# Two decoder stages as one: the last cross-attention and the quantised feed-forward in units that pass through both

## The chip, the cores and the metric

The kernel runs on one core of a Trainium2 chip, as one program in one launch. Time is device time in microseconds (us) of one execution, as the median of three runs. A profile of one execution lists each engine's instructions: PE (matmuls; PEld are its weight loads), DVE, ACT, POOL, and the queue SP, which here only issues DMAs and waits. A q behind a name (SPq) marks an instruction of that queue itself.

## The reference

A decoder of two layers on x of shape (16, 256, 128) and a context of shape (16, 64, 96). Each sublayer is added to its input and normalised. The last two sublayers are these:

```python
def _L1_xattn_ref(modality1, modality2, ...):
    x1 = layernorm(modality1, ln1_g, ln1_b)
    x2 = layernorm(modality2, ln2_g, ln2_b)
    q, k, v = x1 @ Wq + bq, x2 @ Wk + bk, x2 @ Wv + bv
    attn = softmax(einsum('bqe,bke->bqk', q, k) * E ** -0.5)
    return einsum('bqk,bke->bqe', attn, v) @ Wo + bo
def _L1_ffn_ref(x, w_gate, w_up, w_down):
    gate = silu(_bitlinear(x, w_gate))
    return _bitlinear(gate * _bitlinear(x, w_up), w_down)
x = _layernorm(x + _L1_xattn_ref(x, ctx_768, ...))
x = _layernorm(x + _L1_ffn_ref(x, ...))
```

`_bitlinear` rounds each row of its input to whole steps of its largest absolute value divided by 127, and the weights to -1, 0 or 1 times their mean absolute value. The hidden width is 512.

## The kernel before

Six stages run one after the other, each with its own buffers and semaphores: a state-space layer (mb), a first cross-attention (xa), a routed feed-forward (ff, in `switch_stage`), self-attention (sa), the last cross-attention (xb, `xattn1_stage`) and the quantised feed-forward (qf, `quant_stage`). A stage reads x from DRAM, writes it back to DRAM, and ends with a barrier of all engines; POOL then clears the stage's semaphores, one instruction for each.

What the last two stages need of the context and the weights is computed ahead, by the class `Ahead`, inside ff: keys `kT`, values already multiplied by the output weights `vo`, and the three rounded weight matrices `wt` with their scales `wmean`. PE and ACT do this while POOL scatters the rows to their experts with 32 indirect DMAs.

In xb and in qf a unit is 512 rows of x: four tiles of 128 rows, each tile a partition for a row. There are eight units. Both stages are software pipelines of three parts, written as a loop over pairs of units (`three_deep`): at step u every engine works on part a of unit u, part b of unit u - 1 and part c of unit u - 2, in a fixed order of its own. In xb, part a is the inner norm (`istats`, `imv`, `irstd`, `xn`), four transposes by PE (`xT`), the affine step on ACT, and the query matmul (`qT`). Part b is scores, maximum, subtraction (DVE), exp (ACT), sum, reciprocal and weighting (DVE). Part c is the transposes of the weights (`pT`), the product with the values, the residual (`xb` is x plus the output bias, by POOL) and its norm. In qf, part a finds each row's scale and rounds x (`am`, `xr`, `xq`, all DVE) and turns it; part b is gate and up products, Silu on ACT, the product `hh` and its row maximum `ham`, and the rounding of the hidden tile (`hr`, `hq`, all DVE); part c turns the hidden tile (`tps`, `hqT`), multiplies by the down weights, and adds and normalises (`r`, `xo`). qf loads x twice, a second time into `xc` for the residual. A norm's power of -1/2 is taken by POOL (`power_of_var`). Rounding is done by adding and taking away the constant ROUND:

```python
V.tensor_scalar(hr[:, t, :], hh[:, t, :], hsc[:, t:t + 1], ROUND, ALU.mult, ALU.add)
V.tensor_scalar(hq[kb][:, t, :], hr[:, t, :], ROUND, 127.0, ALU.subtract, ALU.min)
```

## Time and profile before

| what | value |
| --- | --- |
| median of three runs | 1659.41 us (1650.18 to 1662.52) |
| the profiled execution's own time | 1659.4 us |
| its span, first to last instruction | 1657.5 us |
| busy in the span: PE, DVE, ACT, POOL | 1240.9, 1159.9, 816.3, 850.0 us |
| mean granted clock of PE | 0.857 of full speed |

Busy time is the sum of an engine's instructions; a share of the whole span says little here, since each stage has a limit of its own. The granted clock is given as a share of 2.4 GHz, and 0.5 is the lower of its two levels, 1.2 GHz. A row of a timeline is one instruction or a run of equal ones, with the idle time ahead of it in square brackets and what ended that.

### The profile page before, as it was taken

The numbers are of one execution on the slowest core, as the hardware profiler recorded it, in microseconds if no ns is written. First come the engines' busy times: TensorE is split into PE (matmuls) and PEld (weight loads), VectorE is DVE, ScalarE is ACT, GpSimd is POOL, SyncE is SP. The second block draws the span as 40 slices with busy tenths as digits, with TensorE's granted clock in tenths as the row PEclk, the third lists the DMA queues.
The fourth block names the chain that finished last, engine by engine and source line by source line (L and its number), as shares of the span: only waits on it lengthen the run. The fifth ranks groups of instructions, "written<-read, shape, count | busy, mean of one in ns | idle before, by whom it ended". The sixth has DMA issues, their size and how long they took to land. (4 is left out here: it accounts for less than half of the span.)

```text
span 1657.5 us, 24080 instructions
## 1 busy us (share of the span) xinstructions
PE 1240.9 (75%) x7417; PEld 712.7 (43%) x7444; DVE 1159.9 (70%) x2245; ACT 816.3 (49%) x1337; POOL 850.0 (51%) x891
## 2 busy tenths in 40 slices
PE   4789989989987489999544873599999994773333
PEld 1333444444433336666443773255555552441222
DVE  1699998999989147888542654466676762677886
ACT  3687678578662134444203662166666673222222
POOL 1688989889887004344325454756666621220000
PEclk9799999999989599999856997699999997556566
DMA  4131132132130300000183001000000001111111
GB/s 149 44 102 47 69 109 71 52 111 79 41 101 0 78 4 18 28 21 24 50 247 103 21 24 45 17 8 14 15 14 18 8 8 34 32 38 46 39 51 32
DMA packets 83110, 83.37 MB, mean 50 GB/s; under 512 B 9888, under 2 KB 71904, under 8 KB 82496
## 3 DMA queue, kind: packets, MB, share of 16 engines
q1 hardware_dynamic: 79552, 75.46, 14.7%
q0 software_dynamic: 2304, 4.79, 0.9%
q10 hardware_dynamic: 1152, 1.85, 0.3%
q8 instruction: 53, 0.87, 0.2%
q14 instruction: 49, 0.40, 0.1%
HBM read 63.85 MB, written 18.24 MB: 50 GB/s over the span
## 5 line engine op out<-in xcount | busy, mean ns | idle before, releaser
L655 POOL TENSOR_TENSOR mb_g<-mb_h,mb_crep 128x1024 f32<-128x1024 f32 x128 | 300.5, 2359 | 63.7 <-DVE mb_h L586 54.9
L586 DVE TENSOR_TENSOR_SCAN mb_h<-mb_dA,mb_dBx 128x1024 f32<-128x1024 f32 x128 | 291.5, 2278 | 9.2 <-issue 8.6
L349 PE MATMUL mb_yps<-mb_g,mb_ident 128*128 128x512 f32 x512 | 254.2, 621 | 28.2 <-POOL mb_g L655 28.2
L579 DVE TENSOR_TENSOR mb_dBx<-mb_du,mb_dBx 128x1024 f32<-128x1024 f32 x128 | 155.0, 1211 | 40.5 <-POOL mb_du L687 31.4
L459 ACT ACTIVATE mb_dA<-mb_dl,mb_a_neg 128x510 f32<-128x510 f32 x256 | 166.3, 710 | 24.2 <-DVE mb_h L586 23.9
L1886 DVE TENSOR_REDUCE sa_mx<-sa_mps 128x3 f32<-128x384 f32 x256 | 130.6, 552 | 54.6 <-PE sa_mps L1696 52.5
L1813 ACT ACTIVATE sa_p<-sa_sps 128x384 f32<-128x384 f32 x256 | 112.2, 493 | 95.8 <-PE sa_sps L1712 94.1
L349 PEld LDWEIGHTS mb_yps<-mb_g,mb_ident 128*128 128x128 f32 x512 | 98.7, 197 | 123.9 <-issue 71.0
L989 POOL TENSOR_TENSOR xa_e<-xa_e,xa_rc 128x1024 f32<-128x1024 f32 x32 | 60.2, 1901 | 113.7 <-DVE xa_rc L964 113.7
L336 PE MATMUL mb_dBx<-mb_bc,mb_sel 128*128 128x512 bf16 x234 | 74.0, 392 | 16.1 <-DVE mb_h L586 15.0
L157 POOL TENSOR_TENSOR qf_rstd<-qf_mv,qf_half_neg 128x4 f32<-128x4 f32 x8 | 8.1, 1007 | 145.1 <-DVE qf_mv L141 145.1
L369 PE MATMUL mb_wk<-mb_xnT,mb_w_tap 128*128 128x512 f32 x128 | 63.4, 621 | 1.8 <-ACT mb_xnT L465 0.9
L877 PEld LDWEIGHTS xa_ops<-xa_vp,xa_pT 128*128 128x128 f32 x512 | 60.5, 194 | 7.2 <-issue 7.2
L863 PE MATMUL xa_sps<-xa_kall,xa_xT 128*128 (+1 forms) x128 | 61.6, 606 | 1.0 <-ACT xa_xT L928 1.0
L336 PEld LDWEIGHTS mb_dBx<-mb_bc,mb_sel 128*128 128x128 bf16 x256 | 23.9, 100 | 88.0 <-issue 52.4
L877 PE MATMUL xa_ops<-xa_vp,xa_pT 128*128 128x128 f32 x512 | 60.5, 277 | 0.0
L916 ACT ACTIVATE xa_pT<-xa_tp 128x1024 f32<-128x1024 f32 x32 | 32.8, 1024 | 47.0 <-PE xa_tp L853 47.0
L1310 PE MATMUL ff_hps<-ff_xsT,ff_w1t 128*128 128x128 f32 x320 | 45.3, 289 | 13.9 <-DVE ff_hb L1463 13.9
L920 ACT ACTIVATE xa_e<-xa_e 128x1024 f32<-128x1024 f32 x32 | 33.8, 1057 | 43.1 <-DVE xa_e L957 43.1
L1521 POOL DMA_INDIRECT x_sorted<-ff_x,ff_slot x32 | 31.5, 984 | 40.2 <-DVE ff_ended L1440 30.9
L853 PE MATMUL xa_tp<-xa_ident,xa_e 128*128 128x128 f32 x256 | 35.8, 286 | 20.7 <-ACT xa_vp L925 12.4
L1696 PE MATMUL sa_mps<-sa_mask_q,sa_identb 128*128 128x256 bf16 x256 | 51.4, 283 | 0.0
(354 smaller groups left out, 2949.3 us busy)
## 6 DMA issues: line engine op xcount, KB each, us to landing
mb_crep<-mb_c_rows SPq DMA_DIRECT2D x64, 512.0 KB, 4.0
ff_w<-ff_w_w SPq DMA_DIRECT2D x2, 2048.0 KB, 12.5
x_sorted<-ff_xs SPq DMA_DIRECT2D x1, 2640.0 KB, 17.2
ff_xs<-x_sorted SPq DMA_DIRECT2D x10, 264.0 KB, 5.0
mb_xt<-x SPq DMA_DIRECT2D x8, 256.0 KB, 4.0
x<-mb_xo SPq DMA_DIRECT2D x8, 256.0 KB, 2.3
xa_xt<-x SPq DMA_DIRECT2D x16, 128.0 KB, 2.2
x<-xa_xo SPq DMA_DIRECT2D x16, 128.0 KB, 1.8
```

What stands on the lines that cost most here:

```text
L336: m = pe.matmul(dBx[S % RP][:, e, :], sel[:, 2 * i + e, :], bc[u % 2][:], start=True, stop=True)
L349: m = pe.matmul(yps[:], ident[:], g[S % R][:, e, :], start=False, stop=(i == Q - 1 and e == 1))
L369: m = pe.matmul(wk[:], w_tap[:, c, j * P:(j + 1) * P], xnT[:, :, c:c + T], start=(c == 0), stop=(c == DC - 1))
L459: a = A(dA[S % R][:, e, :, 1:], dl[j][:, :, 1:], ACT.Exp, scale=a_neg[:, j, 2 * i + e:2 * i + e + 1])
L579: V.tensor_tensor(dBx[S % RP][:], du[j][:].unsqueeze(1).broadcast_to([P, 2, N]), dBx[S % RP][:], ALU.mult).then_inc(dBx_done, 1)
L586: V.tensor_tensor_scan(h[S % R][:].rearrange("p e n -> p (e n)"), dA[S % R][:].rearrange("p e b t -> p (e b t)"), dBx[S % RP][:].rearrange ...
L655: G.tensor_tensor(g[S % R][:], h[S % R][:], crep[:, 2 * i:2 * i + 2, :], ALU.mult).then_inc(g_done, 1)
L863: m = pe.matmul(sps[q][:, 8 * c:8 * c + 8, :], xT[:, q * P:(q + 1) * P], kall[:, ub, 8 * c:8 * c + 8, :], start=True, stop=True)
L877: m = pe.matmul(ops[:, q * D:(q + 1) * D], pT[q][:, a, :], vp[k][:, a, :], start=(a == 0), stop=(a == PAIRS - 1))
L989: nc.gpsimd.tensor_tensor(e[kb][q][:], e[kb][q][:], rc[:, q, :].unsqueeze(2).broadcast_to([P, NH, S]), ALU.mult).then_inc(pool_b.sem, pool ...
L1813: A(p[q % 2][:, h % 4, :], sps[h % 2][:, 0:3 * P], ACT.Exp).then_inc(exp_done, 1)
L1886: V.tensor_reduce(mx[:, h, :], mps[(NH * u + h) % MR][:, 0:3 * P].rearrange("p (b k) -> p b k", k=P), axis=AX.X, op=ALU.max).then_inc(max_ ...
```

## The change

The two stages become one, `tail_stage`, with the prefix tl. A unit of 512 rows passes through both sublayers; x between them stays in SBUF (`x5`, four buffers) and is neither stored nor loaded. At step v the engines work on units v (cross-attention), v - 1 (scales and rounding of x), v - 2 (gate, up, hidden) and v - 3 (down product and last norm), and v + 1 (load, statistics, transposes). The code is written out for every step, with no hardware loop.

The inner norm is no longer applied to x. PE turns x itself, and the scores of a row are (x . kk) times that row's `irstd`, plus `c0`: `Ahead` computes `kk` (keys times query weights and the norm's gain, with the mean over the columns taken off) and `c0` (what bias and shift add) for all 1024 keys, by seven more matmuls in ff and three more loads.

Work moves between engines: the rounding product `hr` goes from DVE to ACT, `hq`, the rounding product of x (`grow_x`) and the weighting of the exponentials (`weights`) to POOL, and both outer norms are applied by ACT as scale and shift (`norm5`, `norm7`), for which DVE computes a shift. The core of the diff (prefix and buffers left out):

```diff
+        half = [slice(0, 512), slice(512, 1024)]
+        pe.matmul(banks[0][:, 0:1], self.wq[:], self.g1b1[:, 1:2], start=True, stop=True).then_inc(self.k_mm, 1)
+        pe.matmul(banks[1][:], self.wqT[:], self.kT[:, half[0]], start=True, stop=True).then_inc(self.k_mm, 1)
+        pe.wait_ge(self.k_ev, 1)
+        pe.matmul(banks[0][:], self.wqT[:], self.kT[:, half[1]], start=True, stop=True).then_inc(self.k_mm, 1)
+        pe.wait_ge(self.k_ev, 2)
+        pe.matmul(banks[1][:], self.ones[:], self.kraw[:, half[0]], start=True, stop=True).then_inc(self.k_mm, 1)
+        pe.wait_ge(self.k_ev, 3)
+        pe.matmul(banks[0][:], self.ones[:], self.kraw[:, half[1]], start=True, stop=True).then_inc(self.k_mm, 1)
+        pe.wait_ge(self.k_dve, 2)
+        pe.matmul(banks[1][:], self.cvb[:], self.kT[:, half[0]], start=True, stop=True).then_inc(self.k_mm, 1)
+        pe.wait_ge(self.k_dve, 3)
+        pe.matmul(banks[0][:], self.cvb[:], self.kT[:, half[1]], start=True, stop=True).then_inc(self.k_mm, 1)
+        pe.wait_ge(self.k_ev, 5)
...
+    def vector_keys(self, dve, banks):
+        V = self.nc.vector
+        dve.wait_ge(self.k_ev, 1)
+        V.tensor_scalar(self.cvb[:], self.ones[:], self.cv[:, 0:1], None, ALU.mult).then_inc(self.k_dve, 1)
+        for c in range(2):
+            half = slice(512 * c, 512 * (c + 1))
+            dve.wait_ge(self.k_mm, c + 4)
+            dve.wait_ge(self.k_ev, c + 2)
+            V.scalar_tensor_tensor(self.kk[:, half], banks[1 - c][:], -1.0 / P, self.kraw[:, half], ALU.mult,
+                                   ALU.add).then_inc(self.k_dve, 1)
...
+            ahead.vector_keys(dve, xps)
...
+            def load(u):
+                past(sp, r5_done, u - R3 + 1)
+                sp.dma_start(x4[u % R3][:], x_in[u]).then_inc(x_ld[u % R3], 16)
+            load(0)
             for dst, src in loads:
                 sp.dma_start(dst[:], src).then_inc(w_ld, 16)
-
-            sp_c.begin(sp)
-
-            def load(u, k):
-
-                wait(sp, pool_a, "xb", u - 2)
-                wait(sp, dve_a, "xn", u - 2)
-                sp.dma_start(xt[k][:], x_in[u]).then_inc(x_ld[k], 16)
-
-            def store(u):
-                wait(sp, dve_c, "xo", u)
-                sp.dma_start(x_out[u], xo[:]).then_inc(st, 16)
-                sp.wait_ge(st, 16 * u + 16)
-                sp.sem_inc(sp_c.sem, sp_c.step("stored"))
-            loads_ahead(sp, U, load, store)
+            load(1)
+            load(2)
+            for v in range(U + 3):
+                if v + R3 < U:
+                    load(v + R3)
+                if unit(v - 3):
+                    sp.wait_ge(xo_done, v - 2)
+                    sp.dma_start(x_out[v - 3], xo[(v - 3) % 2][:]).then_inc(st[(v - 3) % 2], 16)
+            for k in range(2):
+                sp.wait_ge(st[k], 16 * (U // 2))
...
+            def turn_h(u, half):
+                pe.wait_ge(hq_done, NT * u + 2 * half + 2)
+                if half == 0:
+                    past(pe, xqT_ev, min(u + 2, U))
+                else:
+                    pe.wait_ge(hT_ev, 2 * u + 1)
...
+            def down(u):
+                past(pe, r7_done, u)
+                for t in range(NT):
+                    pe.wait_ge(hT_ev, 2 * u + t // 2 + 1)
+                    for c in range(FC):
+                        m = pe.matmul(dps[:, t, :], hqT[u % 2][:, t, c * P:(c + 1) * P], wt[:, 2, c * P:(c + 1) * P],
+                                      start=(c == 0), stop=(c == FC - 1))
+                m.then_inc(down_mm, 1)
+
+            turn_x(0)
+            for v in range(U + 3):
+                if unit(v - 2):
+                    gate_up(v - 2, 0)
+                    gate_up(v - 2, 1)
+                if unit(v):
+                    scores(v)
+                if unit(v - 3):
+                    turn_h(v - 3, 0)
+                if unit(v - 2):
+                    gate_up(v - 2, 2)
+                if unit(v - 3):
+                    turn_h(v - 3, 1)
+                if unit(v - 2):
+                    gate_up(v - 2, 3)
+                if unit(v - 3):
+                    down(v - 3)
+                if unit(v - 1):
+                    turn_q(v - 1)
+                if unit(v):
+                    values(v)
+                if unit(v + 1):
+                    turn_x(v + 1)
...
+            def norm5(u):
+                sc.wait_ge(shift5_done, u + 1)
+                past(sc, r7_done, u - 3)
+                for t in range(NT):
+                    i = A(x5[u % 4][:, t, :], r5[u % 2][:, t, :], ACT.Identity, bias=shift5[u % 2][:, t:t + 1],
+                          scale=rstd5[u % 2][:, t:t + 1])
+                i.then_inc(x5_done, 1)
...
+            def gate(u, t):
+                n = u * NT + t
+                sc.wait_ge(gu_mm, n + 1)
+                past(sc, h_done, n - 1)
+                A(gt[n % 2][:], gps[n % 2][:], ACT.Silu, scale=gu[u % 2][:, t, 0:1]).then_inc(g_done, 1)
+
+            def grow(u):
+                sc.wait_ge(hsc_done, u + 1)
+                past(sc, hq_done, NT * (u - 1))
+                for t in range(NT):
+                    A(hr[u % 2][:, t, :], hh[u % 2][:, t, :], ACT.Identity, bias=rounder[:, 0:1],
+                      scale=hsc[u % 2][:, t:t + 1]).then_inc(hr_done, 1)
...
+            turn_x(0)
+            for v in range(U + 3):
+                if unit(v - 2):
+                    gate(v - 2, 0)
+                    gate(v - 2, 1)
+                if unit(v - 3):
+                    turn_h(v - 3, 0)
+                if unit(v):
+                    exp(v)
+                if unit(v - 2):
+                    gate(v - 2, 2)
+                if unit(v - 3):
+                    turn_h(v - 3, 1)
+                if unit(v - 2):
+                    gate(v - 2, 3)
+                if unit(v - 1):
+                    turn_q(v - 1)
+                if unit(v):
+                    turn_p(v)
+                if unit(v + 1):
+                    turn_x(v + 1)
+                if unit(v - 2):
+                    grow(v - 2)
+                if unit(v - 3):
+                    norm7(v - 3)
+                if unit(v):
+                    norm5(v)
...
+            def soften(u):
+                k = u % 2
+                dve.wait_ge(s_mm, u + 1)
+                dve.wait_ge(irstd_done, u + 1)
+                past(dve, pT_mm, u - 1)
+                for t in range(NT):
+                    keys = (UB * u + t // 2) * S
+                    i = V.scalar_tensor_tensor(e[k][:, t, :], sps[:, t * S:(t + 1) * S], irstd[k][:, t:t + 1],
+                                               c0[:, keys:keys + S], ALU.mult, ALU.add)
+                i.then_inc(scaled, 1)
+                dve.wait_ge(scaled, u + 1)
+                then(V.tensor_reduce(mx[:], e[k][:], axis=AX.X, op=ALU.max))
+                V.tensor_tensor(e[k][:], e[k][:], mx[:].unsqueeze(2).broadcast_to([P, NT, S]),
+                                ALU.subtract).then_inc(sub_done, 1)
...
+            def scale_x(u):
+                k = u % 2
+                dve.wait_ge(x5_done, u + 1)
+                then(V.tensor_reduce(am[:], x5[u % 4][:], axis=AX.X, op=ALU.max, apply_absolute_value=True))
+                then(V.tensor_scalar(am[:], am[:], 1e-5, 1.0 / 127.0, ALU.max, ALU.mult))
+                past(dve, xr_done, u - 1)
+                V.reciprocal(scx[k][:], am[:])
+                past(dve, h_done, NT * (u - 1))
+                V.tensor_tensor(gu[k][:], am[:].unsqueeze(2).broadcast_to([P, NT, 2]),
+                                wmean[:, 0:2].unsqueeze(1).broadcast_to([P, NT, 2]), ALU.mult).then_inc(scx_done, 1)
...
+            of_input(0)
+            for v in range(U + 3):
+                if unit(v - 2):
+                    gated(v - 2, 0)
+                if unit(v - 1):
+                    scale_x(v - 1)
+                if unit(v):
+                    soften(v)
+                if unit(v - 2):
+                    gated(v - 2, 1)
+                if unit(v - 1):
+                    quant_x(v - 1)
+                if unit(v):
+                    total(v)
+                if unit(v - 2):
+                    gated(v - 2, 2)
+                if unit(v - 3):
+                    residual7(v - 3)
+                if unit(v - 2):
+                    gated(v - 2, 3)
+                if unit(v - 3):
+                    shifted7(v - 3)
+                if unit(v):
+                    residual5(v)
+                if unit(v + 1):
+                    of_input(v + 1)
+                if unit(v):
+                    shifted5(v)
...
+            def power(dst, src, ready, done, u):
+                pool.wait_ge(ready, u + 1)
+                G.tensor_tensor(dst[u % 2][:], src[u % 2][:, :, 1], half_neg[:].broadcast_to([P, NT]),
+                                ALU.pow).then_inc(done, 1)
...
+            def quant_h(u, t):
+                k = u % 2
+                pool.wait_ge(hr_done, NT * u + t + 1)
+                past(pool, hT_mm, 2 * (u - 2) + t // 2 + 1)
+                G.tensor_scalar(hq[k][:, t, :], hr[k][:, t, :], ROUND, 127.0, ALU.subtract,
+                                ALU.min).then_inc(hq_done, 1)
...
+            power(irstd, imv, ivar, irstd_done, 0)
+            biased(0)
+            for v in range(U + 3):
+                if unit(v - 1):
+                    grow_x(v - 1)
+                if unit(v):
+                    weights(v)
+                if unit(v - 3):
+                    power(rstd7, mv7, var7, rstd7_done, v - 3)
+                if unit(v + 1):
+                    biased(v + 1)
+                if unit(v - 2):
+                    quant_h(v - 2, 0)
+                if unit(v):
+                    power(rstd5, mv5, var5, rstd5_done, v)
+                if unit(v - 2):
+                    quant_h(v - 2, 1)
+                if unit(v + 1):
+                    power(irstd, imv, ivar, irstd_done, v + 1)
+                if unit(v - 2):
+                    quant_h(v - 2, 2)
+                    quant_h(v - 2, 3)
...
-    ("sa", attn_stage, attn_layout), ("xb", xattn1_stage, xattn1_layout), ("qf", quant_stage, quant_layout),
+    ("sa", attn_stage, attn_layout), ("tl", tail_stage, tail_layout),
```

## Rows read from the trace of the kernel before

**Rows 1.** Stretch, its us, busy us of PE, PEld, DVE, ACT, POOL, then clock.
```profile
0.00:1396.50 1396.50, 1122.70 (x6862) 637.73 (x6884) 969.86 (x1604) 752.64 (x1232) 815.87 (x859) 0.91 0.17 52
1396.50:1501.00 104.50, 64.25 (x208) 42.24 (x208) 66.39 (x256) 19.32 (x32) 26.09 (x24) 0.50 0.13 40
1501.00:1657.50 156.50, 53.93 (x347) 32.71 (x352) 123.61 (x385) 44.37 (x73) 8.05 (x8) 0.62 0.14 42
```

**Rows 2.** Timeline at the borders: start us, us, engine, line, operation.
```profile
1394.87 0.35 SPq L2132 DMA_DIRECT2D xb_g1b<-xb_w_g1b  x1
...
1401.13 0.29 DVE L134 BATCH_NORM_STATS2 xb_istats<-xb_xt 128x6 f32<-128x128 f32 x1 [5.85 <-DMA xb_xt<-x]
...
1653.12 0.38 SPq L2368 DMA_DIRECT2D out<-qf_xo  x1
```

**Rows 3.** Lines of qf: count, then busy us, mean ns of one, then idle before.
```profile
L2499 DVE SCALAR_TENSOR_TENSOR qf_hh<-qf_ups,qf_us,qf_gt 128x512 f32<-128x512 f32 x32 | 23.8, 745 | 3.3 <-ACT qf_gt L2438 3.3
L2502 DVE TENSOR_REDUCE qf_ham<-qf_hh 128x1 f32<-128x512 f32 x32 | 22.0, 686 | 1.1
L2438 ACT ACTIVATE qf_gt<-qf_gps,qf_gs 128x512 f32<-128x512 f32 x32 | 21.7, 687 | 20.1 <-PE qf_ups L2390 13.1 <-DVE qf_ham L2502 3.9 <-DVE qf_hh L2499 1.6
...
L2513 DVE TENSOR_SCALAR qf_hr<-qf_hh,qf_hsc 128x512 f32<-128x512 f32 x32 | 13.4, 482 | 0.3
...
L2518 DVE TENSOR_SCALAR qf_hq<-qf_hr 128x512 bf16<-128x512 f32 x32 | 11.4, 421 | 0.0
...
L150 DVE TENSOR_SCALAR qf_xo<-qf_r,qf_mv,qf_rstd 128x128 f32<-128x128 f32 x32 | 8.9, 343 | 9.5 <-POOL qf_rstd L157 9.5
```

**Rows 4.** Timeline of one unit in xb.
```profile
1447.47 0.68 DVE L2252 TENSOR_TENSOR xb_r<-xb_xb,xb_ops 128x512 f32<-128x512 f32 x1
...
1449.87 1.01 POOL L2270 TENSOR_TENSOR xb_rstd<-xb_mv,xb_half_neg 128x4 f32<-128x4 f32 x1 [5.95 <-DVE xb_mv L141]
...
1452.54 1.06 PE L2168 MATMUL xb_tps<-xb_ident,xb_e 128*64 128x128 f32 x4
...
1454.54 2.07 PE L2173 MATMUL xb_ops<-ah_vo,xb_pT 64*128 x8 [0.94 <-ACT xb_pT L2199]
```

**Rows 5.** ACT and POOL in the self-attention: one timeline row, then two lines.
```profile
1203.38 0.87 ACT L1844 ACTIVATE sa_xo<-sa_r,sa_shift,sa_rstd 128x128 f32<-128x128 f32 x2
...
L1828 ACT ACTIVATE sa_qT<-sa_ba 128x1024 bf16<-128x1024 bf16 x16 | 16.4, 1024 | 21.5 <-PE sa_ba L1677 21.4
...
L2006 POOL CAST sa_qs<-sa_dif 128x512 bf16<-128x512 f32 x16 | 9.7, 609 | 1.0
```

**Rows 6.** Lines of xb, POOL and ACT.
```profile
L2281 POOL TENSOR_TENSOR xb_xb<-xb_xt,xb_bo 128x512 f32<-128x512 f32 x8 | 10.1, 1265 | 0.0
...
L2206 ACT ACTIVATE xb_xT<-xb_xps,xb_g1b 128x512 f32<-128x512 f32 x8 | 6.2, 771 | 19.6 <-PE xb_xps L2180 19.6
...
L2199 ACT ACTIVATE xb_pT<-xb_tps 64x512 f32<-64x512 f32 x8 | 4.7, 590 | 24.5 <-PE xb_tps L2168 24.5
...
L2202 ACT ACTIVATE xb_e<-xb_e 128x256 f32<-128x256 f32 x8 | 3.3, 414 | 18.7 <-DVE xb_e L2237 18.7
```

**Rows 7.** Timeline of qf: the first gate, and the sixteen matmuls of one down product.
```profile
1510.18 1.28 ACT L2438 ACT_TABLE_LOAD   x1
...
1511.47 0.69 ACT L2438 ACTIVATE qf_gt<-qf_gps,qf_gs 128x512 f32<-128x512 f32 x1
...
1563.30 1.89 PE L2419 MATMUL qf_ops<-ah_wt,qf_hqT 128*128 128x128 bf16 x16
```

**Rows 8.** Timeline of the first cross-attention: transposes.
```profile
771.86 1.04 PE L853 MATMUL xa_tp<-xa_ident,xa_e 128*128 128x128 f32 x8
```

**Rows 9.** DMA issues in the last two stages: count, KB, us to landing.
```profile
out<-qf_xo SPq DMA_DIRECT2D x8, 256.0 KB, 2.3
```

**Rows 10.** Timeline of the switch stage: PE's first work on sorted rows, idle time before.
```profile
903.52 1.09 PE L1300 MATMUL ff_xps<-ff_ident,ff_xs 128*128 128x128 f32 x4 [20.49 <-DMA ff_xs<-x_sorted]
```

**Rows 11.** One tile: variance add of the first cross-attention, min/median/max ns.
```profile
L141 DVE TENSOR_SCALAR xa_mv<-xa_mv x16: 170/1056/1266, 636.4 to 815.0; 128x2 f32<-128x2 f32 x16
```

668 lines of the change are left out of this document (273 added, 395 removed).

## Prediction

> **What bounds the kernel now.** I cut the span at the borders of the last two stages. The cross-attention (xb) takes 104.5 us and the quantised feed-forward (qf) 156.5 [rows 1]; the rest, 1396.5 us, the change touches in one place only. Look at the busy columns of these stretches: in xb no engine is full (PE 64 of 104.5, DVE 66), in qf DVE is busy 123.6 of 156.5 and POOL 8. So qf is bound by DVE, and xb by a relay in which each engine waits for the next. The timeline borders [rows 2] give the stretch that I compute with: the first load of xb is issued at 1394.87, its first DVE operation runs at 1401.13, and the last store of qf is issued at 1653.12. That is 258.25 us, 16 passes of one unit each (8 in xb, 8 in qf), with two fills, two drains and a border between them. The lines of qf show what fills DVE: product and reduction of the hidden tile 23.8 + 22.0 us, rounding hr and hq 13.4 + 11.4, the norm's output 8.9 [rows 3]. The timeline of one xb unit shows the relay: the add that starts the residual norm at 1447.47, POOL's power at 1449.87, four transposes that take PE 1.06 us, eight matmuls 2.07 [rows 4], at a granted clock of 0.50 for the whole stage [rows 1], the lower of the two levels.
>
> **The change part by part.** DVE loses hr (to ACT), hq (to POOL) and four groups of 32 operations on 128 columns like qf_xo's 8.9 us: three norm outputs and the rounding of x. That is about 24.8 + 35.6 = 60 of its 190 us. It gains the four scaled adds that replace the inner norm (half as wide as qf_xo's 0.343 [rows 3]; estimate 0.85 us a unit) and two shifts (0.2 each), about 11 us in all. Some 140 us remain, 17.5 a unit with the short gaps between dependent operations: no unit can take less. But a unit now passes through one list on each engine in a fixed order, so I walked one full step (all units present) from row durations. I start where ACT begins the four operations of norm5, since the next step can't begin its gate before them.
>
> 1. ACT: norm5 takes 1.66 (two such operations take 0.87 [rows 5]), gate 0 0.69 [rows 3]. With a handoff 2.4.
> 2. DVE: product and reduction 1.45; maximum of x over 512 columns 0.69 and three four-column operations, 1.3; soften (four scaled adds, then maximum and subtraction over 256 columns, some 0.42 each by exp's width [rows 6]) 1.75. Now at 6.9.
> 3. ACT: exp 0.41 [rows 6], then the table load that brings Silu back, 1.28 [rows 7], gate 2 0.69, the second half of the hidden transposes, 1024 columns, 1.02 [rows 5]. Now at 10.4. The load for exp itself runs while ACT waits for soften.
> 4. PE: the second half of the down product, half of 1.89 [rows 7], can't start before that. Behind it stand the transposes of x (bf16; estimate 0.6) and of the weights, 1.06 [rows 4]. Now at 13.1.
> 5. ACT copies them, 0.59 [rows 6], with handoffs 0.9; PE multiplies by the values, 2.07, and turns the next x, 1.06 [rows 4]. Now at 17.1.
> 6. ACT copies x (0.6), does hr in four operations (two pointer operands as in xb_xT, 0.77 [rows 6], overlapping: 2.85), norm7 (1.66). The next norm5 starts at 22.3.
>
> So ACT's list, not DVE's sum, closes the loop: DVE stands idle from its last operation of a step until gate 0, some 3 us, and 0.6 us more for the down product. POOL carries three powers (1.01 each [rows 4]), one add of 1.27 [rows 6], the weights, and the two roundings. Its two-step rounding of 512 columns appears nowhere in the trace: bounds are the cast, 0.61 [rows 5], and the two-input add, 1.27 [rows 6]; I take 0.7, as it reads one tensor like the cast. At either end power5 is done by 21.0, before norm5 could start, so the range gets nothing from it. If PE ran at the upper level, its matmuls would take half as long (in the first cross-attention eight such transposes take 1.04 us, twice as many as here in that time [rows 8]); steps 4 and 5 would lose 2.8 us, and then the way over DVE, POOL and shift5 ends last at 20.4. These are the bounds of a step, 20.4 and 22.3; I take 22.0, since the granted clock was 0.50 in xb and 0.62 in qf [rows 1].
>
> At the first of these loads a page speaks against the change. The rows: the load takes 1.28 us and the gate starts 0.01 us after it [rows 7]. The Trainium skill, page "ScalarE: Activation LUTs", section "What ACT_TABLE_LOAD costs", gives 1283 ns and a drain of some 1380 ns on top, 2.66 us a switch, and its section on table sets says to batch calls by set, which the interleaving of exp and Silu undoes. By the page a switch on the chain would cost 1.38 us more (an estimate from its figures), and the sum would be some 10 us higher, 1621.
>
> **Fill.** x is now the first load (a store of that size lands in 2.3 us [rows 9]; estimate 2.8), and three constants follow instead of five that came before. Unit 0 goes alone through transposes, copy, scores, soften, exp, weights, values, residual norm (2.4 us from add to power [rows 4]) and statistics of the next x: 19.9 us to norm5. The second step has no gates, 15.2. The third has gates but no down product, 20.4. Four full steps at 22.0 and one without a next x (20.5) make 108.5. Drain: step 9 has no scores (18.1), step 10 ends with norm7 of unit 6 (14.5), step 11 is transposes, down product, norm and output alone (9.9): 42.5. Sum 206.5, against 258.25.
>
> **Around it.** From the last store's issue to the end of the span pass 4.4 us [rows 1, 2], of which the store takes 2.3 [rows 9]. The 2.1 left I put on POOL clearing the 24 semaphores of qf and the shared part, 0.09 each. Now 57 are cleared: 2.9 us more (bounds 0 and 2.9). The **folding** of norm and query into the keys is extra work in the switch stage: six f32 matmuls of 512 columns (each about 1.06 or 2.07 us by clock, as eight narrower ones cost 2.07 [rows 4]), one small one, five copies, three DVE operations: 10 to 16 us in a chain. Its cover is PE's 20.5 us idle until the sorted rows arrive behind POOL's scatters [rows 10], so I cost it at nothing; without that cover it would be 10 to 16. Three more loads of 0.5 us issue go ahead of the experts' weights on SP, under the same scatters.
>
> **DVE held by POOL.** The variance add of the first cross-attention takes 0.17 alone, but 1.06 in the median, when POOL is in a long operation [rows 11]: DVE stands until POOL is through. The new stage gives POOL ten more operations a unit, and DVE has seven such small or rounding operations. In my walk three fall on a busy POOL, beside the closing chain, not on it. I allow 1 us over fill and drain; bounds 0 and 2 us a step.
>
> Sum: 1659.4 - 258.25 + 206.5 + 2.9 + 1 = 1611.5, say **1611 us**, of the profiled execution's own time (span 1657.5 and 1.9 around), which is also the median of the three runs (1659.41). They spread over 0.7%, so under 1% is no change that they can tell.
>
> **Rivals.**
> - Clock. With PE busier, the stage is granted the upper level. For it: in qf it rises to 0.62 with PE busy a third of the time. Against: xb at 0.50 with PE busy 61% [rows 1]. Steps at 20.4 save 8 us, and fill and drain, where PE is in the chain all along, 7: 1596. Chance 0.15.
> - DVE becomes the bound through POOL's hold. Two us a step on variance, clip and statistics put shift5 at about 24 instead of 20.5: 1.7 us more in eight steps: 1625. Chance 0.15.
> - Table switches that stall ACT as long again as the load, 1.28 us [rows 7], on the chain ahead of gate 2 in six steps and of the first gate: 9 us, 1620. Against: the gate that follows at once in the row. Chance 0.05. The page named above states such a drain.
> - The fold isn't covered, or the chain is longer by as much again (a matmul waits for DVE, whose part stands behind the experts' bias): 12 us, 1623. Chance 0.04.
> - Slower than before: POOL's two-step roundings with a pointer operand. A unit has four of 512 columns and four of 128 (less than half as long by cast and copy), so 5.6 times the long one, and 5 us else. Below 3 us each they hide; the gain is gone when a step takes 29 us, so from 4.3 us each, 3.4 times the two-input add. At 5 us each the step is 33, and the time 1690. Nothing in the rows is so slow. Chance 0.04.
>
> **How the numbers follow.** My case (steps of 21.2 to 22.8, 1604 to 1620) has 0.57; with the rivals that makes 1.00. The range has to leave out no more than a fifth: from the clock case, 1594, to above the three longer ones, 1632. Every case but POOL's is faster by over 1% (below 1643). As several walks of this kind may miss in the same direction, I give 0.07 to no change and take it from the faster ones: 0.89, 0.07, 0.04.
>
> **What would show it.** Steps 22 us apart between the four operations of norm5, with DVE waiting for ACT's gate 0 some 2 to 3 us at each step's start; DVE's busy time in the stage near 130 us; 13 more table loads, each followed at once by its activation; PE's granted clock near 0.6; the power ahead of shift5 behind POOL's first rounding; the fold's matmuls ended before 903 us. I am wrong if the steps are set by DVE with no wait (then 18 us each and some 1585), if rounding on POOL takes over 3 us, or if the sorted rows find PE still in the fold.

## The result, and the profile after

The changed kernel took 1611.62 us (median of four runs, 1603.44 to 1612.38) beside 1654.80 for the kernel before: a ratio of 0.9725, 95% interval 0.9667 to 0.9783. The forecast was 1611, its range 1594 to 1632. The profiled execution took 1611.13 us, its span 1609.2.

First the stretch from the first load of the new stage to the issue of its last store, and one full step of it (us, then busy us of each engine, granted clock, DMA):

```profile
core 0: us, PE busy (x) PEld busy (x) DVE busy (x) ACT busy (x) POOL busy (x), PEclk, DMA share, GB/s
1394.06:1602.25 208.19, 104.21 (x536) 71.88 (x544) 132.11 (x466) 116.70 (x189) 112.91 (x104) 0.55 0.07 20
1468.98:1490.46 21.48, 13.46 (x67) 9.54 (x68) 17.02 (x58) 14.92 (x25) 14.19 (x14) 0.54 0.10 26
```

258.25 us [rows 2] have become 208.19. DVE's work has fallen from 190 us [rows 1] to 132, ACT and POOL now carry 117 and 113, and no engine is full, not even in a full step: that is a relay, as xb was. The clock is where it was. From the last store's issue to the end of the span 6.95 us pass instead of 4.4. Before the stage nothing moved: its first load comes at 1394.06, before at 1394.87.

In the kernels below, the stages ahead of this one are the same (but for run 10), and yet that load comes anywhere from 1387 to 1400 us. The stage itself repeats far better: run 10 below has the stage of the change, run 11 that of run 1 (with test instructions behind POOL's last power), and they take 208.29 and 197.92 us for it beside 208.19 and 197.76. So below I compare the stage, from the first load's issue to the last store's, and take times of whole runs only where the difference is larger than that.

One full step in the timeline (start, us, engine, line, operation; in brackets the idle time before it and who ended it), cut to the operations that the forecast walked through:

```profile
1487.00 1.92 POOL L2589 TENSOR_SCALAR tl_hq<-tl_hr 128x512 bf16<-128x512 f32 x1 [1.46 <-ACT tl_hr L2358]
1488.92 1.63 ACT L2371 ACTIVATE tl_xo<-tl_r,tl_shift,tl_rstd 128x128 f32<-128x128 f32 x4
1489.00 1.02 POOL L2562 TENSOR_TENSOR tl_rstd<-tl_mv,tl_half_neg 128x4 f32<-128x4 f32 x1
1490.05 0.16 DVE L2465 SCALAR_TENSOR_TENSOR tl_shift<-tl_mv,tl_rstd 128x4 f32<-128x4 f32 x1 [0.58 <-POOL tl_rstd L2562]
1490.46 1.63 ACT L2339 ACTIVATE tl_x<-tl_r,tl_shift,tl_rstd 128x128 f32<-128x128 f32 x4
1492.00 1.24 ACT L2352 ACTIVATE tl_gt<-tl_gps,tl_gu 128x512 f32<-128x512 f32 x2
1492.70 0.75 DVE L2490 SCALAR_TENSOR_TENSOR tl_hh<-tl_ups,tl_gu,tl_gt 128x512 f32<-128x512 f32 x1 [2.49 <-ACT tl_gt L2352]
1495.29 0.56 DVE L2476 TENSOR_TENSOR tl_gu<-tl_am,ah_wmean 128x8 f32<-128x8 f32 x1
1497.56 0.42 ACT L2328 ACTIVATE tl_e<-tl_e 128x256 f32<-128x256 f32 x1 [2.11 <-DVE tl_e L2438]
1497.99 1.28 ACT L2352 ACT_TABLE_LOAD   x1
1499.29 0.69 ACT L2352 ACTIVATE tl_gt<-tl_gps,tl_gu 128x512 f32<-128x512 f32 x1
1499.88 1.01 ACT L2364 ACTIVATE tl_hqT<-tl_tps 128x1024 bf16<-128x1024 bf16 x1
...
1503.94 2.07 PE L2252 MATMUL tl_ops<-ah_vo,tl_pT 64*128 64x128 f32 x8 [0.68 <-ACT tl_pT L2333]
1507.58 2.92 ACT L2358 ACTIVATE tl_hr<-tl_hh,tl_rounder,tl_hsc 128x512 f32<-128x512 f32 x4
1510.40 1.64 ACT L2371 ACTIVATE tl_xo<-tl_r,tl_shift,tl_rstd 128x128 f32<-128x128 f32 x4
1511.94 1.25 ACT L2339 ACTIVATE tl_x<-tl_r,tl_shift,tl_rstd 128x128 f32<-128x128 f32 x3
```

From one norm5 (L2339) to the next it is 21.48 us, three times in a row. Read ACT's column: growing (hr), norm7, norm5 and the gate follow each other with no idle time, and DVE waits 2.49 us for that gate. But look at POOL above it as well: its first rounding takes 1.92 us, the power for norm5 stands behind that, and shift5 is there only 0.25 us before norm5 starts. From the growing on, the way over POOL is a close second.

Two groups of the stage's lines (busy us, mean ns of one, idle before and its releaser), POOL's rounding of the hidden tile and PE's transposes, which wait for it:

```profile
L2589 POOL TENSOR_SCALAR tl_hq<-tl_hr 128x512 bf16<-128x512 f32 x32 | 61.5, 1921 | 18.2 <-ACT tl_hr L2358 16.2
L2279 PE MATMUL tl_tps<-tl_identb,tl_hq 128*128 128x128 bf16 x128 | 16.5, 309 | 58.6 <-POOL tl_hq L2589 58.6
```

The rounding was forecast at 0.7 us within bounds of 0.61 and 1.27 [rows 5, 6]; it takes 1.92, and 58.6 us of PE's idle time end with it. In the drain, where no newer unit is left to work on, that shows: from the last norm5 at 1553.53 to the last store at 1602.25 it is 48.7 us, not 42.5. The second row below is the four roundings of one unit, 7.92 us on end.

```profile
1553.53 1.63 ACT L2339 ACTIVATE tl_x<-tl_r,tl_shift,tl_rstd 128x128 f32<-128x128 f32 x4
...
1568.28 7.92 POOL L2589 TENSOR_SCALAR tl_hq<-tl_hr 128x512 bf16<-128x512 f32 x4 [1.74 <-ACT tl_hr L2358]
...
1602.25 0.37 SPq L2221 DMA_DIRECT2D out<-tl_xo  x1
```

### The profile page after: what moved, and what is told of

The parts are those of the page before. It is cut to its first block and busy times, and to the rows that moved or that the text cites. A ratio compares the mean times of both kernels' runs of the same rounds, so it can differ in the third digit from the quotient of the medians.

```text
span 1609.2 us, 23346 instructions
## 1 busy us (share of the span) xinstructions
PE 1231.3 (77%) x7412; PEld 710.3 (44%) x7442; DVE 1103.1 (69%) x2072; ACT 872.1 (54%) x1426; POOL 928.5 (58%) x963
## 5 line engine op out<-in xcount | busy, mean ns | idle before, releaser
L2589 POOL TENSOR_SCALAR tl_hq<-tl_hr 128x512 bf16<-128x512 f32 x32 | 61.5, 1921 | 18.2 <-ACT tl_hr L2358 16.2
L2279 PE MATMUL tl_tps<-tl_identb,tl_hq 128*128 128x128 bf16 x128 | 16.5, 309 | 58.6 <-POOL tl_hq L2589 58.6
L917 ACT ACTIVATE xa_pT<-xa_tp 128x1024 f32<-128x1024 f32 x32 | 32.8, 1024 | 46.9 <-PE xa_tp L854 46.9
L921 ACT ACTIVATE xa_e<-xa_e 128x1024 f32<-128x1024 f32 x32 | 33.8, 1057 | 42.6 <-DVE xa_e L958 42.6
L472 ACT ACTIVATE mb_xz<-mb_wk,mb_conv_b 128x512 f32<-128x512 f32 x16 | 11.0, 687 | 78.0 <-PE mb_wk L370 78.0
```

The costliest lines, as they stand in the source:

```text
L2589: G.tensor_scalar(hq[k][:, t, :], hr[k][:, t, :], ROUND, 127.0, ALU.subtract, ALU.min).then_inc(hq_done, 1)
```

## The experiments

My theory: ACT's list closes the steady step, POOL's rounding has its price in the drain, and the gain comes from DVE's work being spread. Rivals: DVE's sum (or POOL's hold on it) closes the step; POOL's list closes it; the gain comes from the joining of the two stages alone. The steps below are from norm5 to norm5 in the full steps (in the seventh run, from its place on DVE), the drain is from the last norm5 to the last store. Steps, drains and stages are read from one profile of each run. Runs 8, 10 and 11 each ask one question outside of this table and were timed once. The edits are cut to what matters: lists of an engine's order and remarks behind # are mine, not code.

| run | step | drain | stage | time, median | ratio to before, 95% |
|---|---|---|---|---|---|
| the change | 21.48 | 48.7 | 208.2 | 1611.6 | 0.9725 (0.9667-0.9783) |
| 1 rounding on DVE | 20.97 | 42.0 | 197.8 | 1595.9 | 0.9643 (0.9595-0.9692) |
| 2 norm5 first | 21.74 | 50.8 | 209.6 | 1616.2 | 0.9746 (0.9699-0.9794) |
| 3 both | 20.06 | 42.6 | 194.1 | 1597.4 | 0.9645 (0.9598-0.9692) |
| 4 one table | 20.40 | 48.7 | 202.2 | 1605.6 | 0.9680 (0.9628-0.9731) |
| 5 both, and two more | 19.43 | 42.8 | 191.6 | 1595.3 | 0.9625 (0.9599-0.9651) |
| 6 one operation | 21.09 | 43.2 | 201.2 | 1609.8, one run | |
| 7 nothing spread | 22.83 | 41.1 | 205.7 | 1612.1 | 0.9722 (0.9690-0.9753) |
| 9 a growing on DVE | 19.25 | 41.0 | 188.6 | 1591.2 | 0.9585 (0.9562-0.9608) |
| 12 cheap form | 20.97 | 42.4 | 198.5 | 1611.9, with eight test instructions | |

**1. The rounding of the hidden tile on DVE.**

```diff
-G.tensor_scalar(hq[k][:, t, :], hr[k][:, t, :], ROUND, 127.0, ALU.subtract, ALU.min)   # POOL, around power5
+V.tensor_scalar(hq[k][:, t, :], hr[k][:, t, :], ROUND, 127.0, ALU.subtract, ALU.min)   # DVE, four behind shift5
```

> The hidden part's rounding (four instructions of 1.92 us on POOL) goes to DVE, behind the fifth norm's shift, four instructions of about .42 us (the query rounding's row, 128x512 fp32 to bf16, .43). If ACT's list closes the step (theory): DVE has the room, since it waits 2.49 us for gate 0, so the step doesn't grow; with POOL silent in that stretch DVE's two small scale instructions fall from .56 to .13 and the step goes from 21.48 to about 20.9. In the drain the four roundings of a unit end .4 instead of 5 us behind the growing of the hidden part, and the time from the last steady norm to the last store falls from 48.7 to 40 to 43. Sum: about 1601 to 1604 us. If DVE's sum closes it (rival): 17.0 + 1.7 us of work and its waits behind gate 0 and the down products give a step of 22.5 or more and a time at or above 1611. If POOL closes it (rival): the step falls by all that POOL had behind it, to 20.0 or less.

Measured: step 20.97, drain 42.0. The timeline of the same place:

```profile
1479.79 1.43 DVE L2529 TENSOR_SCALAR tl_hq<-tl_hr 128x512 bf16<-128x512 f32 x4
1480.83 1.63 ACT L2339 ACTIVATE tl_x<-tl_r,tl_shift,tl_rstd 128x128 f32<-128x128 f32 x4
...
1483.07 0.75 DVE L2490 SCALAR_TENSOR_TENSOR tl_hh<-tl_ups,tl_gu,tl_gt 128x512 f32<-128x512 f32 x1 [1.86 <-ACT tl_gt L2352]
1485.47 0.13 DVE L2476 TENSOR_TENSOR tl_gu<-tl_am,ah_wmean 128x8 f32<-128x8 f32 x1
```

Four roundings fit into DVE's wait for the gate, which is still 1.86 us long behind them: DVE's sum doesn't close the step. The step lost 0.51 us, about what DVE had been held: gu takes 0.13 instead of 0.56 with POOL silent, and the clip of x's maximum ahead of it 0.17 instead of 0.36. The drain lost 6.7 us. So the theory's numbers hold for both; the time is 5 us below the expected 1601, and the stage of this execution began 7 us earlier, in a part that is the same.

**2. norm5 ahead of norm7 on ACT.**

```diff
 ACT:   gate 0, [norm7 of unit v - 4,] gate 1, ..., grow
-       norm7(v - 3), norm5(v)
+       norm5(v)
 POOL:
-       quant_h 0, power5, quant_h 1
+       power5, quant_h 0, quant_h 1
```

> ACT runs the fifth norm right behind the growing of the hidden part, and the seventh norm of the older unit one step later, between gates 0 and 1; POOL makes the fifth norm's power before the first rounding of the hidden part. Nothing else is changed. If ACT's list closes the step (theory): gate 0 starts 1.1 us earlier (norm 7 no longer stands ahead of it), and the step falls from 21.48 to 20.4 to 21.0, the upper end where POOL's roundings, begun 2 us later, hold back the query's rounding by up to .6. If POOL closes it (rival): POOL has the same work and begins its roundings later, so the step stays at 21.5 or grows to 22 or more. If DVE's sum closes it (rival): no change of the step, 21.5. The drain hardly changes. Time by the theory 1606 to 1611.

Measured: a step of 21.74. The theory missed, and the rival for POOL was right. The chain of waits of one step (start, us, what):

```profile
1517.15 1.92 POOL tl_hq L2591
...
1519.15 1.03 POOL tl_irstd L2564
...
1520.27 1.92 POOL tl_hq L2591
...
1522.27 2.10 POOL tl_hq L2591
...
1524.46 1.44 POOL tl_xr L2578 x4
1525.90 0.02 issue
1525.92 0.04 DVE tl_xq L2485
```

POOL's list stands there without a gap, and the rounding of x (xq) waits for it. In this order, with the power ahead of all the roundings and ACT's list shortened, POOL's closes the step. I had put its hold at 0.6 us at most; it took all of the gain. How far POOL stood behind ACT in the change's own order this run can't say, since it moves both lists; run 4 says more on that.

**3. Both.**

```diff
+the edit of run 1 and the edit of run 2
```

> The hidden part's rounding on DVE and the fifth norm ahead of the seventh on ACT, with POOL's power free to start at once. If ACT's list closes the step (theory): the two gains add, .6 and 1.1 us a step: 19.6 to 20.0 us, the drain 38 to 42 us, in all 1594 to 1600 us. If POOL closed it: the second change is worth nothing on top of the first. If DVE's sum closes it: 22.5 us a step as for the first change alone.

Measured: 20.06, just above the 19.6 to 20.0 expected, as the drain of 42.6 is above 38 to 42; but the step is 0.9 less than with the first edit alone. The move that was worth nothing with POOL's roundings is worth 0.9 without them: so ACT's list did close the loop. The stage is 194.1 us, 3.7 less than in run 1; the times of whole runs don't tell the two apart. DVE is now busy 17.69 us of 20.05.

**4. No table of its own for the gate.**

```diff
-A(gt[n % 2][:], gps[n % 2][:], ACT.Silu, scale=gu[u % 2][:, t, 0:1])
+A(gt[n % 2][:], gps[n % 2][:], ACT.Identity, bias=half_neg[:, 0:1], scale=gu[u % 2][:, t, 0:1])
```

> The gate's SiLU is replaced by a plain scaled copy (x scaled less a half), so that ACT needs no table of its own for it; this changes what is computed. Theory (ACT's list closes the loop and the load of the SiLU table behind the exponential is a link of it): 1.28 us less in each of the six steps that have both an exponential and gates, a step of 20.2 us, and 7 to 9 us less in all: 1602 to 1605 us. The load of the exponential's table lies in ACT's wait for DVE and gives nothing. If DVE's sum or POOL closes the step (rivals): the loads are hidden, the step stays at 21.5 and the time at 1611.

This version has no Silu: it computes something else than the reference and serves for its time alone. Measured: 20.40, the drain as it was. ACT's timeline behind the exponential:

```profile
1494.48 0.42 ACT L2328 ACTIVATE tl_e<-tl_e 128x256 f32<-128x256 f32 x1 [3.23 <-DVE tl_e L2438]
1494.80 0.76 ACT L2352 ACTIVATE tl_gt<-tl_gps,tl_half_neg,tl_gu 128x512 f32<-128x512 f32 x1
```

The load of 1.28 us between exponential and gate was a link of the chain and its removal gives 1.08 a step (the gate's form is 0.07 to 0.09 longer). POOL's list, unchanged, allows 20.40 when the whole relay comes earlier; it had not closed 21.48, and in the change's order the list as a whole stood at least 1.08 us behind.

**5. Bias earlier on POOL, aggregation later on DVE.**

```diff
 POOL:  weights(v)
+       biased(v + 1)
        power7(v - 3)
-       biased(v + 1)
 DVE:   residual5(v), bn_stats of input v + 1
-       bn_aggr of input v + 1, shifted5(v)
+       shifted5(v), ..., bn_aggr of input v + 1
```

> On top of the two moves of the third run: POOL adds the bias to the next input right behind the softmax weights, in a stretch where it waits for DVE for 4 us, instead of beside DVE's small scale instructions; and DVE aggregates the next input's statistics behind the fifth norm's shift instead of ahead of it. In the run with both moves the chain of waits shows DVE nearly all the time (17.7 of 20.05 us busy), so DVE now closes the loop, and each piece taken from its path should count: the clip of the hidden maxima .92 to .2 us, the shift .4 us earlier. Theory: a step of 18.8 to 19.3 us, the stage 4 to 6 us shorter than with both moves (194.1 us from the first load to the last store). Rival (ACT still closes it, with the exponential, the load of the table, gate 2 and the turn of the hidden part): at most .3 us a step less, 19.8 or more.

Measured: 19.43, between the two expectations, the stage 2.5 us shorter and not 4 to 6. In the chain of waits the way goes through ACT again: the four growings make 13.4% of it, norm5 7.1%. Each piece counted until the next engine's list was there.

**6. One operation in POOL's rounding.**

```diff
-G.tensor_scalar(hq[k][:, t, :], hr[k][:, t, :], ROUND, 127.0, ALU.subtract, ALU.min)
+G.tensor_scalar(hq[k][:, t, :], hr[k][:, t, :], ROUND, None, ALU.subtract)
```

> The changed kernel with POOL's rounding of the hidden part as one operation (the rounding constant is subtracted, the bound of 127 is left out, which changes nothing where the scale keeps the values at or below it). Theory: POOL's price goes by the number of its operations; a plain POOL copy of 128x512 took .61 us in the attention stage, so one operation takes .6 to 1.2 us instead of 1.92. The step, closed by ACT's list, goes only from 21.48 to about 20.9 (DVE no longer held), the third step from 20.6 to 19.2, the drain from 48.7 to 43 to 45 us. Rival: the price goes by columns and types alone; 1.9 us, and nothing moves.

Measured: 1494 ns each instead of 1921, outside of both expectations; drain 43.2 as expected, step 21.09 instead of 20.9, and the third step 20.45, where 19.2 was expected. An operation less gives 0.43 us; three quarters of the price lie elsewhere.

**7. Joined, but nothing spread.**

```diff
-ACT:  norm5, norm7, grow;  POOL: grow_x, weights, biased, quant_h
+DVE:  V.tensor_scalar(x5, r5, mean, rstd, ALU.subtract, ALU.mult) and the like: all of these, POOL the powers alone
```

> One stage of four-step units as in the change, but the work that it spreads goes back to DVE: both outer norms, the growing and the rounding of the hidden part, the growing of the quantised input, the softmax weights and the input's bias; POOL keeps the powers alone. Worked out: DVE's 17.0 us of work in a step less .8 of being held, and 1.7 + 1.9 + 2.4 + 1.4 + .7 + .4 more, makes 24.7 us. Theory (merging the two stages lets one chain's DVE work fill the other's waits, and spreading is the second half of the gain): DVE closes the step at 25 to 26.5 us, the stage takes 222 to 236 us where the two stages before took 258.3 and the change 208.2, and the time is 1626 to 1640 us. Rival A (the gain is all from the spread): the stage at 250 us or more. Rival B (the spread is worth little, ACT's list or the loop's latency sets the step wherever the work is): the step within 1.5 us of 21.5, the time within 12 us of 1611.

Measured: 22.83 us a step and a stage of 205.7 us, 2.5 less than the change. The same stretch of the kernel before (its two stages), then this run's stage and one step of it:

```profile
1394.87:1653.12 258.25, 118.18 (x555) 74.95 (x560) 190.06 (x642) 63.69 (x105) 34.15 (x32) 0.57 0.14 41
1396.08:1601.78 205.70, 106.00 (x536) 74.75 (x544) 177.64 (x626) 71.23 (x93) 27.11 (x24) 0.54 0.07 20
1470.03:1492.86 22.83, 12.46 (x67) 8.86 (x68) 22.07 (x80) 9.35 (x12) 3.40 (x4) 0.57 0.08 24
```

DVE is busy 22.07 of 22.83 us, so DVE closes this one; I had worked out 24.7. Of the 2.6 us between, some 1.2 are that I priced each operation by its mean, where four of one kind behind each other overlap (four roundings take 1.43, not 1.68); 0.6 are that three small operations lose 1.4 us with POOL quiet, not the 0.8 allowed; and 0.3 are the two shifts, which this kernel doesn't need. This is the run that corrected me most. Rival B came true, by numbers if not by its reason: joining (with the fold) is worth 52.6 us, 12.4 of them less work on DVE (190.1 to 177.6) and 40.1 less standing still (68.2 to 28.1). Spreading took another 5 us of work from DVE in each step, got 1.35 of them back in the step, and lost 7.7 in the drain. Most of that loss is POOL's rounding and not the spreading as such: with the rounding on DVE (run 1) the spread stage is 7.9 us shorter than this one, in run 9 17.1.

**8. 33 semaphores more in the kernel before.**

```diff
 st = s.sem("st")
+unused = [s.sem(f"unused{k}") for k in range(33)]
```

> The kernel before, with 33 semaphores more in its last stage that nobody waits for; only their clearing at the end is added. Theory (each clearing costs .088 us on POOL at the end): the stretch from the last store's landing to the end of the span grows from 4.4 by 2.9 to about 7.3 us. Rival (the longer end of the changed kernel has another cause): it stays at 4.4.

Measured, from the last store's issue (there the 4.4 begin, not at its landing): issue at 1652.94, end of the span at 1659.7, so 6.76 us, 2.4 more, 0.072 us for each semaphore. That explains the change's 6.95 but for 0.2 us.

**9. One growing in four on DVE**, on top of run 5.

```diff
-for t in range(NT):        # ACT, grow
+for t in range(NT - 1):
+V.tensor_scalar(hr[k][:, NT - 1, :], hh[k][:, NT - 1, :], hsc[k][:, NT - 1:NT], ROUND, ALU.mult, ALU.add)   # DVE
```

> The fifth run's kernel, with the growing of every unit's last tile (one of four) on DVE, ahead of the roundings, instead of on ACT. In the fifth run the chain of waits goes through ACT again (the turn of x, four growings of .72 us, the fifth norm), and DVE was busy 16.9 of 19.43 us. Theory (ACT's list closes the step): .7 us less on ACT, DVE takes .48 us in its wait for gate 0, so the step falls to 18.7 to 19.0 us and the stage from 192 to 186 to 190 us. Rival (DVE's sum closes it): the step grows by up to .5 us, to 19.5 to 19.9.

Measured: step 19.25, less than hoped, third step 18.5 instead of 19.2, stage 188.6, time 1591.22: a ratio of 0.9585 (0.9562 to 0.9608). This version is faster than both kernels; its interval doesn't touch that of the change. The chain of waits now goes over DVE from the down product on (both residual norms, the last hidden product and its scales), then POOL's power and norm5, and otherwise through ACT only at gate 0 and from the exponential to the second turn of the hidden tile: ACT's list was closing the step by 0.2 us and no more.

**10. The fold twice.**

```diff
+pe.matmul(banks[1][:], self.wqT[:], self.kT[:, half[0]], start=True, stop=True)
 pe.matmul(banks[1][:], self.wqT[:], self.kT[:, half[0]], start=True, stop=True).then_inc(self.k_mm, 1)
 ...
```

> The changed kernel with each of the fold's six large matmuls issued twice (the same products again), 6 us more on TensorE ahead of the third stage. Theory (the fold lies in TensorE's wait for the sorted rows): that wait, 12.57 us in the changed kernel, falls to about 6.5 us, it still ends with the rows' arrival, and the first stage's end to the third stage's first product takes as long as before; the time within its noise of 1611. Rival (the rows' arrival hangs on something that the fold holds up): the wait stays at 12 us or so and the time grows by 6 us.

PE's timeline, first of the change, then of this run: the fold's last matmul pair, then the first work on sorted rows with its wait.

```profile
889.50 1.02 PE L1101 MATMUL ff_xps<-ah_kT,ah_cvb 128*128 128x512 f32 x2
903.09 1.09 PE L1345 MATMUL ff_xps<-ff_ident,ff_xs 128*128 128x128 f32 x4 [12.57 <-DMA ff_xs<-x_sorted]
```

```profile
886.90 1.02 PE L1107 MATMUL ff_xps<-ah_kT,ah_cvb 128*128 128x512 f32 x2
895.80 1.09 PE L1351 MATMUL ff_xps<-ff_ident,ff_xs 128*128 128x128 f32 x4 [7.88 <-DMA ff_xs<-x_sorted]
```

The doubling made PE's part 4.8 us longer, not 6; the wait shrinks by 4.7 us and still ends with the rows. From the end of the last matmul ahead of the fold it is 19.3 us to that point in both. So the fold's matmuls cost no time; its copies and DVE operations were not doubled.

**11. Forms of POOL's work, by themselves**, on top of run 1.

```diff
+for r in range(2):                                       # behind POOL's last power
+    G.tensor_scalar(slim[r][:], x, ROUND, 127.0, ALU.subtract, ALU.min)          # L2614
+    G.tensor_scalar(slim[2 + r][:], x, ROUND, None, ALU.subtract)
+    G.tensor_scalar(wide[r][:], x, ROUND, 127.0, ALU.subtract, ALU.min)
+    G.tensor_scalar(wide[2 + r][:], x, ROUND, None, ALU.subtract)
+    G.tensor_copy(slim[4 + r][:], x)
+    G.tensor_copy(wide[4 + r][:], x)
+    G.tensor_scalar(wide[6 + r][:], x, irstd[0][:, 0:1], ROUND, ALU.mult, ALU.add)   # L2620
+    G.tensor_scalar(slim[6 + r][:, 0:P], x[:, 0:P], ROUND, 127.0, ALU.subtract, ALU.min)
```

> The first run's kernel with sixteen instructions more on POOL behind its last power, which write to scratch tiles and lengthen the end: a 128x512 fp32 tile rounded with two operations to bf16 and to fp32, with one operation to bf16 and to fp32, copied to bf16 and to fp32, grown with a scale for each partition, and a 128x128 tile rounded with two operations. POOL runs them with the other engines nearly silent. Theory (POOL's price goes by operations: the rounding took 1.92 us with two, 1.49 with one, beside DVE): alone 1.8 to 1.95 with two, 1.4 to 1.5 with one, .6 for a copy, whichever the output; 128 columns of two operations .45 to .5. Rival A (the narrow output is what costs): the fp32 outputs take .4 us less. Rival B (POOL was slowed by DVE's work beside it): all of them .3 us or more shorter than in the changed kernel.

```profile
1596.66 1.92 POOL L2614 TENSOR_SCALAR tl_slim<-tl_x 128x512 bf16<-128x512 f32 x1
1598.64 1.49 POOL L2615 TENSOR_SCALAR tl_slim<-tl_x 128x512 bf16<-128x512 f32 x1
1600.19 1.92 POOL L2616 TENSOR_SCALAR tl_wide<-tl_x 128x512 f32<-128x512 f32 x1
1602.18 1.49 POOL L2617 TENSOR_SCALAR tl_wide<-tl_x 128x512 f32<-128x512 f32 x1
1603.62 0.61 POOL L2618 CAST tl_slim<-tl_x 128x512 bf16<-128x512 f32 x1
1604.17 0.61 POOL L2619 COPY tl_wide<-tl_x 128x512 f32<-128x512 f32 x1
1604.77 0.69 POOL L2620 TENSOR_SCALAR tl_wide<-tl_x,tl_irstd 128x512 f32<-128x512 f32 x1
```

Alone it is as slow as beside DVE (rival B falls), and the output's type changes nothing (rival A falls). But neither is it the number of operations: the growing's form, two operations, takes 0.69 us, less than half of a single subtraction. The 128x128 tile took 0.64 us with two operations, above the 0.45 to 0.5 expected.

**12. The rounding in the growing's form.**

```diff
-G.tensor_scalar(hq[k][:, t, :], hr[k][:, t, :], ROUND, 127.0, ALU.subtract, ALU.min)
+G.tensor_scalar(hq[k][:, t, :], hr[k][:, t, :], one[:, 0:1], -ROUND, ALU.mult, ALU.add)
+G.tensor_scalar(slim[0][:], x, 1.0, -ROUND, ALU.mult, ALU.add)                    # L2618, behind the last power
+G.tensor_scalar(slim[1][:], x, one[:, 0:1], 127.0, ALU.add, ALU.min)
+G.tensor_scalar(slim[2][:], x, one[:, 0:1], 127.0, ALU.mult, ALU.min)
+G.tensor_scalar(slim[3][:], x, one[:, 0:1], ROUND, ALU.mult, ALU.subtract)
+G.tensor_scalar(slim[4][:], x, -ROUND, 127.0, ALU.add, ALU.min)
+G.tensor_scalar(slim[5][:], x, -ROUND, None, ALU.add)                             # then min alone, mult alone
```

> The changed kernel with POOL's rounding of the hidden part written as the growing is: times a one held in each partition, plus the negative rounding constant (the bound of 127 is left out, which changes nothing where the scale keeps the values at or below it); and eight further forms on scratch tiles behind POOL's last power, which lengthen the end by 5 to 10 us. Theory (the price hangs on the form of the operands or on which operations they are, not on columns, type or DVE beside it: the growing's form took .69 alone): .7 us a rounding in place too, and the forecast's own terms come back: a step of 20.9 to 21.1, the third step 19.2, and the drain, from the last steady norm to the last store, 42 to 43.5 us instead of 48.7. Rival (the growing's form is only cheap with nothing beside it, or for fp32 output): 1.5 us or more in place, the drain at 45 or more. Of the eight forms: if an immediate as first operand is what costs, the three forms with a held first operand take .7 us and those with an immediate 1.5 and 1.9; if it is the operation (subtract, min), the forms with them cost more whatever the operand.

The group of the rounding in its place, then the eight forms in order:

```profile
L2592 POOL TENSOR_SCALAR tl_hq<-tl_hr,tl_one 128x512 bf16<-128x512 f32 x32 | 22.1, 696 | 16.4 <-ACT tl_hr L2360 16.4
...
1592.84 0.62 POOL L2618 TENSOR_SCALAR tl_slim<-tl_x 128x512 bf16<-128x512 f32 x1
1593.53 2.03 POOL L2619 TENSOR_SCALAR tl_slim<-tl_x,tl_one 128x512 bf16<-128x512 f32 x1
1595.53 2.02 POOL L2620 TENSOR_SCALAR tl_slim<-tl_x,tl_one 128x512 bf16<-128x512 f32 x1
1597.63 2.02 POOL L2621 TENSOR_SCALAR tl_slim<-tl_x,tl_one 128x512 bf16<-128x512 f32 x1
1599.72 1.94 POOL L2622 TENSOR_SCALAR tl_slim<-tl_x 128x512 bf16<-128x512 f32 x1
1601.73 1.49 POOL L2623 TENSOR_SCALAR tl_slim<-tl_x 128x512 bf16<-128x512 f32 x1
1603.28 1.49 POOL L2624 TENSOR_SCALAR tl_slim<-tl_x 128x512 bf16<-128x512 f32 x1
1604.74 1.50 POOL L2625 TENSOR_SCALAR tl_slim<-tl_x 128x512 bf16<-128x512 f32 x1
```

The rounding takes 0.70 us in place, the drain 42.4 and the step 20.97. Of the two readings in the expectation neither fits wholly: a held operand isn't what makes it cheap (mult and add with an immediate takes 0.62), nor is one slow operation what makes it dear (mult alone takes 1.50). Of the forms tried only the pair of a multiplication and an addition is fast. The run's own time holds 8.7 us of the eight forms at its end (from its last store's issue at 1595.17 the span has 15.6 us left, the change 6.95).

## Why the prediction was right, and where it wasn't

**The full step.** The walk gave 22.0 (22.3 by its links), the trace 21.48. Its marks, from norm5's start, against the chain of waits of the step from 1490.46: end of the first gate 2.4 / 2.21; end of soften 6.9 / 7.07; end of the second turn of the hidden tile 10.4 / 10.44; end of the weights' transposes 13.1 / 12.81; end of the next x's turn 17.1 / 16.61; next norm5 22.3 / 21.48. ACT's list closes the loop, as said (runs 3 and 4), and DVE waits 2.49 us for gate 0, where 2 to 3 were said. From the first gate to the end of soften the walk is 0.4 us short (4.5 for 4.86); behind that it is too long, above all in three places: PE's product and transposes (2.7 for 2.37), the values and the next turn (4.0 for 3.80), and the end, ACT's turn, growing and norm7 at 5.2 us, which overlap and take 4.87. DVE's sum doesn't set the step, as said; it is lower than said, 132 us in the stage and not some 140. The four groups of 32 operations that leave DVE took 40.7 us in the kernel before, not 35.6, and the weighting, 3.4 us there, leaves it too.

**The price of POOL's rounding** is the step that failed. I bounded a form that the trace doesn't show by a cast and by an addition of two tensors, took 0.7, and let the range get nothing from it. It took 1.92, outside of the bounds by half. That the steady step felt it little was right (0.5 us of 21.5, by runs 1 and 12), though closer than I knew: at 1.92 the power for norm5 comes 0.25 us ahead of being late, and in run 2's order POOL takes over. That "the range gets nothing from it" was wrong, since I followed POOL through the full step alone and not through the drain, where it has no cover: 48.7 instead of 42.5. Run 12, with a rounding of 0.70 us, has a drain of 42.4: the walk of the drain was right, its one price wrong. Its whole stage is 9.7 us shorter than the change's: 6.28 in the drain, 1.35 in the third step and 2.35 in the five steps, less 0.28 in the first two. The Trainium skill, page "GPSIMD Engine Reference", section 3.1, has a best case of about 1.8 cycles for each element, 769 ns for 512, for a tight loop on this engine without branching, and contrasts it with two inputs. The growing's form, 0.69, lies a little below that best case; the rounding's, at 1.92, far above it. The page would have led to about the same 0.7.

**Why the total came out all the same.** Fill and steps were overpriced where the drain was underpriced: the fill took 18.6 + 14.0 + 20.6 instead of 19.9 + 15.2 + 20.4 (2.3 less; the third step is 19.2 without the slow rounding), the five steps 106.2 instead of 108.5, the drain 6.2 more. With the 1 us allowed for DVE's holds that makes 208.2 against 207.5. The agreement within 1 us is partly luck; the steps were forecast 2% too long, the fill 4%, and the drain 13% too short.

**DVE held by POOL.** 1 us was allowed in all. gu, on the chain, took 0.56 instead of 0.13, and run 1 gained 0.51 a step: 2.5 us over five steps. That DVE loses time beside POOL was right, its size too small, and one of the places was on the closing chain after all. The mechanism as told, that DVE stands until POOL is through, fits the clip ahead of gu, which ended at 1495.16 with the first of two roundings on POOL (some 1495.14). It doesn't fit gu, which ended at 1495.85, some 1.3 us before the second; why gu was longer there is not shown.

**Table loads.** 13 loads, seven for the gate and six for the exponential. The gate follows its load at once (0.02 us in the step above); the exponential does not, as the forecast's list of signs has it for all 13, but comes 2.1 to 2.5 us after its load, when DVE is through. Run 4: without the loads, of which only the gate's is on the chain, the step is 1.08 us shorter. The drain of 1.38 us that the Trainium skill, page "ScalarE: Activation LUTs", section "What ACT_TABLE_LOAD costs", adds to a load is in none of the seven switches to the gate; behind the six others ACT waits for DVE, so that they can't show it. By the page the time would have been 1621, by the forecast's estimate from its figures.

**Clearing, fold, clock.** 2.6 us more at the end, forecast 2.9; 0.072 us a semaphore, not 0.09 (run 8, one execution). The fold's matmuls end at 890.5, 12.6 us ahead of the rows, and doubled they cost nothing (run 10). The clock stayed at 0.55, so the rival of the upper level fell; so did those of the tables and the fold. The rival that is slower needed 4.3 us a rounding; there were 1.92.

**The reason behind the number.** I read the gain as DVE's work falling from 190 to some 140 us. Run 7 shows that the joining (with the fold) gives all of the change's gain: with DVE's list at 22.07 us a step, full, the stage is as short as with the spread. The spread has a worth of its own only with the rounding off its slow form: 7 to 8 us in runs 1 and 12, 17 in run 9. I never walked that variant; the forecast didn't depend on it, the understanding does. How much of the 52.6 us is the fold of norm and query, and how much the joining by itself, was not tried.
